# A graph layer on one core: four tiles per chunk without a gather, and the node steps spread over a chunk

## The diff under test

All chunks from number 5 on leave four tiles without a gather; SyncE fetches 56 of their rows, VectorE copies 240 columns and ScalarE 216. The steps of the node chain are put at other places: on VectorE counts, mean, first sum, selu and output go to groups 1, 1, 2, 3 and 4, most of them between two parts of a turn; on TensorE the node's own linear product comes before the sum of group 1, the mean's product after it, the transpose after group 4, and the output product after the first edge products of the next chunk; ScalarE's two steps come one group later. The last chunk has a function of its own.

```diff
-PLAN = [int(c >= 4 and c % 3 == 0) for c in range(CHUNKS)]
-ROWS = 48
+PLAN = [int(c > 4) for c in range(CHUNKS)]
+ROWS = 56
-DVE_TURNS = ((40, 32, 32, 32, 32), (48, 44, 48, 44, 48))
-ACT_TURNS = ((40, 40, 36, 32, 20), (56, 52, 52, 44, 28))
+DVE_TURNS = ((40, 36, 32, 36, 32), (48, 48, 48, 48, 48))
+ACT_TURNS = ((36, 36, 32, 28, 20), (52, 48, 48, 40, 28))
...
-                exp_relu(c, par, 2, fills=fills, later=True)
+                exp_relu(c, par, 2, fills=fills)
+                exp_relu(c, par, 3, fills=fills, later=True)
                 if par == 0:
                     node_exp(k, nd, rows)
                 if fills:
-                    fill(c, 1 - par, 2)
-                exp_relu(c, par, 3, fills=fills, later=True)
+                    fill(c, 1 - par, 3)
+                exp_relu(c, par, 4, fills=fills, later=True)
                 if par == 0:
                     node_vT(k, nd, rows)
                 if fills:
-                    fill(c, 1 - par, 3)
-                exp_relu(c, par, 4, fills=fills)
+                    fill(c, 1 - par, 4)
...
                 for j, (e0, n) in enumerate(parts):
                     listed = addresses(1 - par, e0, n)
-                    if j == 0:
-                        node_part(c, par, q)
-                    elif j == 1 and c >= RAW and par == 0 and q == 1:
-                        node_mean(c // 2 - 1, nd, loop_self, node_rows(c // 2 - 1)[1])
+                    if c >= RAW and (q, j) == (0, 0):
+                        choose_halves(c, par)
+                    if c >= RAW and par == 0:
+                        if (q, j) == (1, 1):
+                            node_counts(k, nd, loop_self, rows)
+                        elif (q, j) == (2, 0):
+                            node_first(k, nd, loop_self, rows)
+                        elif (q, j) == (3, 1):
+                            node_s(k, nd, rows)
                     copy_columns(c, 1 - par, q, e0, listed, ends=j == len(parts) - 1)
-                if c >= RAW and par == 0 and q == 1:
-                    node_first(c // 2 - 1, nd, loop_self, node_rows(c // 2 - 1)[1])
...
+                if c >= RAW and par == 0:
                     if q == 1:
-                        node_counts(k, nd, loop_self, rows)
-                    elif q == 3:
-                        node_s(k, nd, rows)
+                        node_mean(k, nd, loop_self, rows)
                     elif q == 4:
                         free_output(k)
                         node_out(k, k % 2, nd, rows)
...
-                edge_group(c, par, loads, 0)
-                edge_group(c, par, loads, 1)
+                edge_products(c, par, loads, 0)
+                if par == 1:
+                    node_out(k, nd, rows)
+                sum_group(c, par, 0)
+                edge_products(c, par, loads, 1)
                 if par == 0:
-                    node_first(k, c * CG)
+                    node_first(k)
+                sum_group(c, par, 1)
+                if par == 0:
+                    node_second(k, c * CG)
                 edge_group(c, par, loads, 2)
                 edge_group(c, par, loads, 3)
+                edge_group(c, par, loads, 4)
                 if par == 0:
                     node_vT(k, nd, rows)
-                edge_group(c, par, loads, 4)
-                if par == 0:
-                    node_out(k, nd, rows)
```

More of the change, by code:

```diff
@@ L985, in turn @@
                 parts = parts_of(c, q)
+                k = c // 2 - 1
+                rows = node_rows(k)[1] if c >= RAW else 0
                 for j, (e0, n) in enumerate(parts):
                     listed = addresses(1 - par, e0, n)
-                    if j == 0:
-                        node_part(c, par, q)
-                    elif j == 1 and c >= RAW and par == 0 and q == 1:
-                        node_mean(c // 2 - 1, nd, loop_self, node_rows(c // 2 - 1)[1])
-                    copy_columns(c, 1 - par, q, e0, listed, ends=j == len(parts) - 1)
-                if c >= RAW and par == 0 and q == 1:
-                    node_first(c // 2 - 1, nd, loop_self, node_rows(c // 2 - 1)[1])
[L996 to L1001, removed]
-                if par == 0:
-                    k = c // 2 - 1
-                    rows = node_rows(k)[1]
+                    if c >= RAW and (q, j) == (0, 0):
[7 more added lines that the diff above has]
+                            node_s(k, nd, rows)
+                    copy_columns(c, 1 - par, q, e0, listed, ends=j == len(parts) - 1)
+                if c >= RAW and par == 0:
                     if q == 1:
-                        node_counts(k, nd, loop_self, rows)
-                    elif q == 3:
-                        node_s(k, nd, rows)
+                        node_mean(k, nd, loop_self, rows)
                     elif q == 4:
@@ L1011, in node_part, with chunk, last_chunk @@
                         node_out(k, k % 2, nd, rows)
-            def chunk(c, par, fills=True):
+            def chunk(c, par):
                 for q in range(CG):
[L1015 to L1023, removed]
+                    message_sum(c, par, q)
+                    turn(c, par, q)
+                    message_out(c, par, q)
+            def last_chunk(c):
+                k = c // 2 - 1
+                rows = node_rows(k)[1]
+                for q in range(CG):
+                    message_sum(c, 0, q, fills=False)
+                    if q == 0:
+                        choose_halves(c, 0)
+                    elif q == 2:
+                        node_counts(k, nd, loop_self, rows)
+                        node_mean(k, nd, loop_self, rows)
+                        node_first(k, nd, loop_self, rows)
+                    elif q == 4:
+                        node_s(k, nd, rows)
+                    message_out(c, 0, q, fills=False)
+                free_output(k)
+                node_out(k, k % 2, nd, rows)
             for c in range(RAW):
@@ L1042, in _ @@
             nc.vector.tensor_tensor(flag[:, 1:2], flag_f[:, :], late[0:1, :], ALU.add).then_inc(flag_ok, 1)
-            chunk(CHUNKS - 1, 0, fills=False)
+            last_chunk(CHUNKS - 1)
             dve.wait_ge(acc_ok, GROUPS - 1)
@@ L1158, in sum_group, with edge_products @@
                 last.then_inc(agg_ok, 1)
-            def edge_group(c, par, loads, q, first=False):
+            def edge_products(c, par, loads, q, first=False):
                 slot = (par + q) % 2
@@ L1180, in edge_group, with node_linear @@
                 last.then_inc(z_ok, 1)
+            def edge_group(c, par, loads, q, first=False):
+                edge_products(c, par, loads, q, first)
                 if not (first and q == 0):
                     sum_group(c, par, q, first)
-            def node_linear(k, w, rows, held, sums, summed):
+            def node_linear(k, w, rows, held):
                 pe.wait_ge(w.o, k + 1)
@@ L1188, in node_linear, with node_sums @@
                 mm(y_ps(rows), ones[:, 0:rows], b_h[:, :], start=False, stop=True)
-                pe.wait_ge(*summed)
+            def node_sums(w, rows, sums):
                 for b in range(2):
@@ L1192, in node_linear, with node_first, node_second @@
                 last.then_inc(w.yz, 1)
-            def node_first(k, groups):
+            def node_first(k):
                 r0, rows = node_rows(k)
-                node_linear(k, nd, rows, pairs[:, r0:r0 + rows],
-                            acc[0:D + 1, 2 * r0:2 * (r0 + rows)].rearrange("p (r two) -> p r two", two=2), (acc_ok, groups))
+                node_linear(k, nd, rows, pairs[:, r0:r0 + rows])
+            def node_second(k, groups):
+                r0, rows = node_rows(k)
+                pe.wait_ge(acc_ok, groups)
+                node_sums(nd, rows, acc[0:D + 1, 2 * r0:2 * (r0 + rows)].rearrange("p (r two) -> p r two", two=2))
             def node_vT(k, w, rows):
@@ L1234, in _ @@
             chunk(CHUNKS - 1, 0, (CHUNKS + 1) // 2)
+            node_out(TAIL - 1, nd, PAIR_ROWS)
             sum_group(CHUNKS, CHUNKS % 2, 0)
@@ L1246, in _ @@
                         mm(ps[0:D + 1, 2, :], S[:, 0, 0, :], hot_wide, start=True, stop=True).then_inc(slow_agg, 1)
-            node_first(TAIL, GROUPS)
+            node_first(TAIL)
+            node_second(TAIL, GROUPS)
             node_vT(TAIL, nd, PAIR_ROWS)
@@ L1252, in _ @@
                 with pe.Fori(0, CHUNKS) as m:
-                    node_linear(m, ag, FIRST_ROWS, again_h, again_tot.rearrange("p (r two) -> p r two", two=2), (ag.copied, m + 1))
+                    pe.wait_ge(ag.copied, m + 1)
+                    node_linear(m, ag, FIRST_ROWS, again_h)
+                    node_sums(ag, FIRST_ROWS, again_tot.rearrange("p (r two) -> p r two", two=2))
                     node_vT(m, ag, FIRST_ROWS)
```

## The program it belongs to

```python
h = maximum(layernorm(x), 0)
m = selu(concat(h[src], edge_attr) @ W1a + b1a) @ W1b + b1b     # one message per edge
mean = segment_sum(m, dst) / maximum(counts, 1)
out = x + selu(concat(h, mean, u[0]) @ W2a + b2a) @ W2b + b2b   # one row per node
```

## Where the time went without the edit

| | |
|---|---|
| median of 3 runs | 3430.84 us (3430.09 to 3432.32) |
| profiled execution, its span | 3432.01 us, 3430.2 us |
| TensorE busy | 2597.5 us, 76% (granted clock 0.509) |
| VectorE busy | 2430.1 us, 71% |
| ScalarE busy | 2832.5 us, 83% |
| GpSimd busy | 2564.5 us, 75% |
| columns copied on VectorE (L895) | 23224, 1530.4 us busy, 461.7 us of issue before them |
| columns copied on ScalarE (L664) | 23224, 2217.6 us busy |
| VectorE's wait for the node mean (L956), for the node output (L977) | 175.7 us, 134.7 us |

### One profiled run, no edit

How to read it: one execution, slowest core, us unless ns; L and a number is a source line. 1 busy time by engine, 2 the same in 40 slices (tenths; PEclk the granted TensorE clock), 3 DMA queues, 4 the chain that set the end, 5 groups by cost and what they waited for, 6 DMA issues and landing times.

```text
span 3430.2 us, 101081 instructions
## 1 busy us (share of the span) xinstructions
PE 2597.5 (76%) x14370; PEld 2432.2 (71%) x14370; DVE 2430.1 (71%) x26483; ACT 2832.5 (83%) x24773; POOL 2564.5 (75%) x2724
## 2 busy tenths in 40 slices
PE   5877777777777777777777777777777777777777
PEld 4777777776777777777667777777767777777776
DVE  6677777776777777777777776777777777677775
ACT  5788888888888888888888888888888888888886
POOL 6777777777777777777777777777777777777775
PEclk8555555555555555555555555555555555555555
DMA  6333333333333333333333333333333333333332
GB/s 155 63 66 67 77 68 67 66 69 77 66 67 66 72 71 68 67 66 67 79 65 67 66 67 77 68 67 66 67 77 68 67 66 67 78 68 67 66 70 43
DMA packets 164930, 241.10 MB, mean 70 GB/s; under 512 B 82427, under 2 KB 111169, under 8 KB 156128
## 3 DMA queue, kind: packets, MB, share of 16 engines
q1 hardware_dynamic: 76926, 144.38, 19.0%
q0 software_dynamic: 86912, 89.17, 14.0%
q10 hardware_dynamic: 418, 1.08, 0.1%
HBM read 227.27 MB, written 7.12 MB: 68 GB/s over the span
## 4 chain that ended last, share of the span: by engine, by line
DVE 51%; PE 23%; issue 16%; DVEq 5%; ACT 5%; DMA 1%; SPq 0%; ACTq 0%
DVE ps L895 34%; PE ps L1157 8%; PE ps L1171 7%; DVEq L884 5%; DVE S L946 5%; DVE Z L941 4%; ACT ps L664 3%; DVE hot L930 2%; PE ps L1191 2%; DVE cols L905 1%; PE ps L1208 1%; PE ps L1178 1%; PE ps L1188 1%; DVE acc L915 1%; PE ps L1207 1%
## 5 line engine op out<-in xcount | busy, mean ns | idle before, releaser
L516 POOL DMA_INDIRECT G<-message_table,idx x2666 | 2516.1, 944 | 826.9 <-issue 788.4
L664 ACT COPY ps<-pairs 128x1 f32 x23224 | 2217.6, 152 | 196.0 <-issue 131.6
L895 DVE TENSOR_REDUCE ps<-pairs 128x1 f32 x23224 | 1530.4, 151 | 467.5 <-issue 461.7
L1171 PE MATMUL ps<-W_edge,ea 65*128 65x64 f32 x6250 | 1477.6, 423 | 2.9 <-DVE flag L1042 2.5
L1171 PEld LDWEIGHTS ps<-W_edge,ea 65*128 65x128 f32 x6250 | 1409.1, 333 | 20.0 <-issue 17.2
L1157 PE MATMUL ps<-hot,S 128*65 128x32 f32 x6250 | 796.8, 295 | 758.0 <-DVE acc L915 747.9
L1157 PEld LDWEIGHTS ps<-hot,S 128*65 128x65 f32 x6250 | 736.8, 228 | 843.7 <-DVE S L946 843.0
L671 ACT ACTIVATE E<-Z,ln_alpha 128x320 f32<-128x320 f32 x625 | 349.5, 559 | 350.1 <-DVE Z L941 345.4
L941 DVE TENSOR_TENSOR Z<-G,ps 128x320 f32<-128x320 f32 x615 | 292.3, 475 | 24.3 <-PE ps L1178 20.6
L946 DVE SCALAR_TENSOR_TENSOR S<-E,ps 128x320 f32<-128x320 f32 x625 | 298.5, 478 | 7.0 <-ACT ps L672 7.0
L672 ACT ACTIVATE ps<-Z 128x320 f32<-128x320 f32 x625 | 261.9, 419 | 0.0
(11 more groups left out here) (108 smaller groups left out, 699.6 us busy)
## 6 DMA issues: line engine op xcount, KB each, us to landing
ea<-edge_t SPq DMA_DIRECT2D x125, 800.0 KB
G<-message_table SPq DMA_DIRECT2D x5904, 0.2 KB
G<-message_table,idx POOLq DMA_INDIRECT x2666
x_sb<-half_of SPq DMA_DIRECT2D x166, 84.0 KB
x_sb<-half_of SPq DMA_DIRECT2D x80, 116.0 KB
sq<-x SPq DMA_DIRECT2D x62, 50.0 KB
out<-sq SPq DMA_DIRECT2D x61, 50.0 KB
idx<-src_t SPq DMA_DIRECT2D x125, 12.5 KB
```

The costliest lines, as they stand in the source:

```text
L516: pool.indirect_dma_start(dst_rows, None, table, bass.IndirectOffsetOnAxis(idx[part][:, tile:tile + 1], 0)).then_inc(signal, 16)
L664: last = nc.scalar.copy(act_ps[:, k:k + 1], pairs[:, held_at(value, PAIRS_AT, NODES // 2)])
L895: last = nc.vector.tensor_reduce(out=dve_ps[par][:, e:e + 1], in_=pairs[:, held_at(value, PAIRS_AT, NODES // 2)], op=ALU.add, axis=AX.X)
L1171: last = mm(z_ps(slot)[:, t * D:(t + 1) * D], ea[par][0:D + 1, e0:e0 + TILE], W_edge[:, :], start=True, stop=not (offloaded and (q, t) in ...
```

## Measured

Slower: a run takes 10.6% more time than it did.

The changed kernel took 3795.76 us (3793.51 to 3799.02, four runs) against 3431.58 us for the kernel before on the same chip: a ratio of 1.1062, 95% interval 1.1043 to 1.1081, or 364 us more. The prediction was 3640 us with a range of 3590 to 3700: slower was right, the size was not.

A forecast was written before the change was run, and what follows sets the result against it. The prediction took VectorE to pace the kernel, GpSimd being as full. Odd chunks of 28.2 us and even ones of 28.8 gave a mean of 28.5, 1.75 more in 120 chunks: +210 us, 3640 us, range 3590 to 3700.

The forecast's parts named there:

- VectorE paces after the change: Whole kernel: VectorE's chunk sets the time, mean 28.5 us after against 26.7 before, +210 us over 120 chunks.
- GpSimd's saving is idle time: GpSimd: 80 gathers fewer, 100 us of its work, go to its slack and do not shorten the kernel.
- most of the node waits go: VectorE, even chunk: the two node waits of 2.91 and 2.15 us are removed, as products are issued earlier or requested later.
- 0.8 come back as address loads: VectorE, even chunk: waits that ran beside address loads let these show again, so 28.8 us instead of 28.0.
- the memset's price: VectorE, odd chunk: the extra memset and the larger halves together raise 28.0 us to 28.2.
- the larger halves: VectorE, odd chunk: the larger column halves, with the extra memset, raise 28.0 us to 28.2.
- The 75 ns per column: VectorE's column copies: 64 more columns cost 4.80 us per chunk, 75 ns each, used to price the added columns.
- forecast at 28.0 us: VectorE, odd chunk: 22.61 us plus 72 columns at 0.075 us gives 28.0, before larger halves and extra memset.
- what bounded the kernel before: Kernel before: VectorE paces and never waits for a gather; GpSimd is as full, about 27 us per chunk.
- rival of 3331 us: Whole kernel: if GpSimd set the end and copies fitted into gaps, 80 x 1.25 us come off; faster given 0.05.

## Looking back

### Why the prediction was right in sign and wrong in size

**The main cause is VectorE's chunk.** Every chunk from the fifth on copies 240 columns on VectorE, where the average chunk copied (2 x 168 + 232)/3 = 189 before, and a chunk takes 29.83 us in place of 26.79. With the columns traded and the node chain left alone the kernel took 3988.3 us, 556 us more than before. The changed kernel, 364 us slower, is that loss less the 193 us that the moved node chain gives back.

**Right: VectorE paces after the change, GpSimd's saving is idle time, and most of the node waits go.** The 80 saved gathers turned into waiting: GpSimd waits 407.4 us for VectorE's Z, 21.6 before. It is not ScalarE that paces: VectorE's messages wait 7.8 us for it in the whole kernel, and taking 0.96 us per chunk off VectorE alone (the memset, below) made the kernel 113 us faster. The forecast was that 5.06 us of node waits leave an even chunk and 0.8 come back as address loads, a net 4.3. Without the memset the even chunk took 29.20 us, against 33.82 with the columns and the old chain, where the node wait hides the gap behind the memset: 4.6 saved. What came back was 0.98 us of address loads in group 1, and also a wait of 1.0 us for ScalarE's part of the selu in group 3, which the prediction did not have.

**Failed: the memset's price.** The prediction put the larger halves and the extra memset together at 0.2 us of an odd chunk and at nothing in an even one. The added tile's memset costs 0.96 us per chunk: with the memset, and the wait for it, in two chunks only, the kernel took 3683.1 us, 113 us less. With all memsets and waits kept but the memset issued one group earlier it took 3690.5 us. So it is the wait that costs. VectorE first has to see its own memset end, and only then are Z and the loads of 24 addresses behind it issued: 1.12 us of issue before the first part of group 1, none listed in group 2. Before the change this was paid in one chunk of three at most, and in an even chunk it lay under the wait for TensorE (group 1 of the even chunks that fill 168 columns took 7.26 us with the memset and 7.26 without). The kernel before showed it: in its odd chunks that fill 168 columns, group 1 took 4.50 us with the memset and 3.65 without, but the groups behind it made that up, so that the chunks took 22.62 and 22.56 us. With 48 columns per turn nothing makes it up: group 2 of an odd chunk takes 5.34 us in the changed kernel and 5.34 without the memset. The Trainium skill (Advanced Engine Details and Errata, Sequencer Loop) says that engine instructions are pushed into a queue, where they wait for their semaphores, and that a sequencer starts control instructions itself. The trace agrees in so far as the loads of groups 2 to 4 run beside the work before them; that a wait not yet fulfilled, ahead of the loads, stops them is what the two memset runs show. This term holds about 100 of the 154 us by which the predicted rise of 210 us fell short of the measured 364: 113 less some 12 for the 0.2 us per odd chunk that had been allowed.

**Failed, smaller: the last columns of an even chunk and the new end of the node chain.** The 75 ns per column came from whole chunks with 168 and 232 columns. In the smaller ones Z sometimes waited for TensorE's products (0.24 us in one such group) and the loads behind it then showed (0.67 us), so that part of the added copying fitted into time already lost. For the odd chunks this average served: from 168 columns to 240 they were forecast at 28.0 us without the halves and the memset, and with the columns traded and the old chain they took 29.00, of which the memset accounts for about 1.0. For the step from 232 to 240 it was too small: an even chunk with the old chain grew from 32.79 to 33.82 us, 0.13 each and not 0.075, about 60 x 0.43 = 26 us. With sixteen columns given to ScalarE, four less in a turn saved 0.12 us each. The node output, now at the end of group 4, is followed by a slower group 0 of the odd chunk: 7.06 us, against 6.58 with the same columns and the old chain, about 60 x 0.48 = 29 us. Most of it, 1.19 us against 0.78, is issue before that chunk's halves of columns (L905). That this comes from the output's wait holding up the loads for the next chunk is likely, but was not tried by itself.

**Right, but nearer to another limit than it looked: what bounded the kernel before.** The prediction had it paced by VectorE with GpSimd as full. VectorE never waited for a gather to speak of (2.1 us idle in all at L930), but GpSimd stood close behind it: its last gather ended at 3408.6 of 3430.2 us, and with only the node chain spread the kernel took 3424.5 us, 8 less, with VectorE waiting 154 us for gathers. The 193 us that the same node chain is worth with the new columns were out of reach there. The prediction's rival of 3331 us had the saved gathers set the end and wanted the new columns to fit into VectorE's gaps; 120 chunks of 29.8 us say that they do not.

### What to carry to other kernels

When two engines are full at once, relieving one gains little, and work moved from one to the other has to be priced on the one that receives it. Here 80 gathers of 1.25 us, 100 us of GpSimd, were bought with 6104 columns on VectorE that made the kernel 556 us longer by themselves. A wait on a result of the same engine can cost more than the length of that result where loads of registers stand behind it (here 0.96 us for a memset of 0.11); issue the producer a stage earlier. Take a slope only from stages that the same engine limits at both ends.

### What was not expected of the hardware

Address loads between two parts of a turn show as 0.56, 0.71 and 0.97 us of issue on VectorE for parts of 16, 20 and 24 columns (means over the timelines), about 50 ns for each further address. On ScalarE parts of 24 lose more time than smaller parts do: 0.45 us of issue before a second part of 24 in the changed kernel, 0.21 between parts of 20 in both (means). In the changed kernel's ScalarE timeline a turn of 48 columns comes in two parts of 24:

```profile
1532.66 0.56 ACT L671 ACTIVATE E<-Z,ln_alpha 128x320 f32<-128x320 f32 x1
1533.13 0.42 ACT L672 ACTIVATE ps<-Z 128x320 f32<-128x320 f32 x1
1534.21 2.29 ACT L664 COPY ps<-pairs 128x1 f32 x24 [0.66 <-issue]
1536.94 2.29 ACT L664 COPY ps<-pairs 128x1 f32 x24 [0.44 <-issue]
1539.17 0.56 ACT L671 ACTIVATE E<-Z,ln_alpha 128x320 f32<-128x320 f32 x1
```

From one exponential to the next it took 1539.17 - 1532.66 = 6.51 us. With 52 columns, in three parts of at most 20, the kernel before needed 5.73:

```profile
1501.50 0.56 ACT L671 ACTIVATE E<-Z,ln_alpha 128x320 f32<-128x320 f32 x1
1501.97 0.41 ACT L672 ACTIVATE ps<-Z 128x320 f32<-128x320 f32 x1
1502.34 4.95 ACT L664 COPY ps<-pairs 128x1 f32 x52
1507.23 0.56 ACT L671 ACTIVATE E<-Z,ln_alpha 128x320 f32<-128x320 f32 x1
```

So ScalarE's four columns less made its turn longer. It cost the changed kernel next to nothing, since VectorE's messages waited only 7.8 us for ScalarE in all.
